# Working out each node's first attention maximum inside the attention pass

## The edit

The block of the first maxima is gone. Its VectorE instructions become a function that runs at the head of VectorE's program in the pass itself, and its two loads of the attention vector go to the head of SyncE's. The scratch tile `tmp` is now allocated for the whole pass. There is no new wait between engines.

```diff
-        att = sb("att", [P, F])
-        with nc.sbuf_tensor(name + "_tmp", [P, UN, F], F32) as tmp, nc.Block() as block:
-            parts = att[:].rearrange("p (h c) -> p h c", h=GAT_HEADS)
-            @block.sync
-            def _(sp):
-                for h in range(GAT_HEADS):
-                    sp.dma_start(parts[:, h, 0:C], att_w[h:h + 1, :].to_broadcast([P, C])).then_inc(loaded, 16)
-            @block.vector
-            def _(ve):
-                v = nc.vector
...
+        att, tmp = sb("att", [P, F]), sb("tmp", [P, UN, F])
+        parts = att[:].rearrange("p (h c) -> p h c", h=GAT_HEADS)
+        def first_tops(ve):
+            v = nc.vector
...
+            v.tensor_scalar(parts[:, :, 0:C], parts[:, :, 0:C], 1.0 - SLOPE, None, ALU.mult).then_inc(init, 1)
+            ve.wait_ge(init, 1)
+            with ve.Fori(0, T // UN) as i:
+                lk = link(ve, init, i, 3, 1)
+                five = lambda b: b[:, bass.ds(i * UN, UN), :]
+                lk(v.tensor_tensor(tmp[:], five(acc), five(nxr), ALU.max))
+                lk(v.tensor_tensor(tmp[:], tmp[:], att[:].unsqueeze(1).to_broadcast([P, UN, F]), ALU.mult))
+                lk(v.tensor_reduce(five(g.top).rearrange("p t h -> p (t h)"), tmp[:].rearrange("p t (h c) -> p (t h) c", c=C + 3), AX, ALU.add))
...
         @block.sync
         def _(sp):
+            for h in range(GAT_HEADS):
+                sp.dma_start(parts[:, h, 0:C], att_w[h:h + 1, :].to_broadcast([P, C])).then_inc(loaded, 16)
             if mixer:
                 mixer.load(sp)
             half_lists(sp, c, g, idx, tno, got, listed, mixed)
...
         @block.vector
         def _(ve):
             v = nc.vector
+            first_tops(ve)
```

More of the change, by code:

```diff
@@ new lines, in gat @@
+        att, tmp = sb("att", [P, F]), sb("tmp", [P, UN, F])
+        parts = att[:].rearrange("p (h c) -> p h c", h=GAT_HEADS)
+        def first_tops(ve):
+            v = nc.vector
+            v.memset(parts[:, :, C:C + 1], 1.0 - SLOPE)
+            v.memset(parts[:, :, C + 1:C + 2], 0.0)
+            v.memset(parts[:, :, C + 2:C + 3], 1.0)
+            v.memset(acc[:, T, :], 0.0)
+            v.memset(nxr[:, T, :], 0.0)
+            v.memset(g.top[:, T, :], 0.0)
+            ve.wait_ge(loaded, 16 * GAT_HEADS)
+            v.tensor_scalar(parts[:, :, 0:C], parts[:, :, 0:C], 1.0 - SLOPE, None, ALU.mult).then_inc(init, 1)
[6 more added lines that the diff above has]
+                lk(v.tensor_reduce(five(g.top).rearrange("p t h -> p (t h)"), tmp[:].rearrange("p t (h c) -> p (t h) c", c=C + 3), AX, ALU.add))
```

## What the kernel has to compute

```python
def gatv2_conv(x, src, dst, Wl, Wr, att, b, heads, c_out):
    n = x.shape[0]
    xl = (x @ Wl).reshape(n, heads, c_out)
    xr = (x @ Wr).reshape(n, heads, c_out)
    e = jax.nn.leaky_relu(xl[src] + xr[dst], NEG_SLOPE)
    logit = jnp.einsum('ehc,hc->eh', e, att)
    m = jax.ops.segment_max(logit, dst, num_segments=n)
    a = jnp.exp(logit - m[dst])
    denom = jax.ops.segment_sum(a, dst, num_segments=n)
    alpha = a / denom[dst]
    out = jax.ops.segment_sum(alpha[:, :, None] * xl[src], dst, num_segments=n)
    return out.reshape(n, heads * c_out) + b
```

## Baseline

| | before |
|---|---|
| median of 3 runs | 4449.49 us (4444.69 to 4450.95) |
| profiled execution | 4442.55 us, span 4440.7 us |
| busy: PE, DVE, ACT, POOL | 2613.3, 2202.6, 1061.2, 2411.5 us |
| 480 gathers of the first pass (L2071, table_l) | 482.3 us, mean 1005 ns; idle before them 197.6 us, of which 140.8 us issue and 30.2 us the first list |
| 480 gathers of the second pass (L2071, table_g) | 510.8 us, mean 1064 ns; idle before them 184.0 us, of which 145.9 us issue and 38.1 us the first list |
| a gather of the second pass with no long VectorE operation beside it | 0.94 us |
| VectorE's wait for gathers in a step of the second pass | some 2.2 us in 5.3 us |

### One profiled run, no edit

One profiled execution on the slowest core, in us unless ns is written; L12 is line 12 of the kernel. 1 busy time (PEld: TensorE's weight loads), 2 busy tenths in 40 slices (PEclk: granted clock), 3 DMA queues, 4 the chain that ended last, 5 costly groups with the idle time before them and its releaser, 6 DMA issues. The chain is left out here.

```text
span 4440.7 us, 61291 instructions
## 1 busy us (share of the span) xinstructions
PE 2613.3 (59%) x12706; PEld 2230.2 (50%) x12706; DVE 2202.6 (50%) x8788; ACT 1061.2 (24%) x3826; POOL 2411.5 (54%) x2443
## 2 busy tenths in 40 slices
PE   0148888239999981718992354653425555532683
PEld 0036666229999981718992243533313343322583
DVE  3457667434444443421225467677447676672122
ACT  0001111002222220101111243443314444430231
POOL 2557777747666664041111577677447777733223
PEclk9566666575555555859996675565667767665897
DMA  7533333323322333014462222222223333321544
GB/s 186 105 82 99 100 99 98 103 59 92 82 82 81 78 88 72 0 58 154 135 204 87 40 56 49 45 55 52 43 61 97 100 98 100 98 44 46 144 129 138
DMA packets 256631, 392.60 MB, mean 88 GB/s; under 512 B 94092, under 2 KB 172962, under 8 KB 256512
## 3 DMA queue, kind: packets, MB, share of 16 engines
q0 software_dynamic: 104928, 271.85, 24.0%
q1 hardware_dynamic: 88714, 73.40, 5.7%
q10 hardware_dynamic: 62870, 46.17, 4.1%
HBM read 331.09 MB, written 60.12 MB: 88 GB/s over the span
## 5 line engine op out<-in xcount | busy, mean ns | idle before, releaser
L2161 PE MATMUL g_ps<-g_scaled,ident 128*128 128x132 f32 (+1 forms) x1920 | 608.8, 487 | 687.1 <-ACT g_scaled L2147 687.1
L2161 PEld LDWEIGHTS g_ps<-g_scaled,ident 128*128 128x128 f32 x1920 | 450.7, 288 | 860.9 <-ACT g_scaled L2147 603.4
L808 POOL DMA_INDIRECT sage_rows<-table_y,sage_idx x480 | 492.2, 1025 | 254.0 <-issue 138.6
L2071 POOL DMA_INDIRECT g_rows<-table_g,g_idx x480 | 510.8, 1064 | 184.0 <-issue 145.9
L2071 POOL DMA_INDIRECT g_rows<-table_l,g_idx x480 | 482.3, 1005 | 197.6 <-issue 140.8
L808 POOL DMA_INDIRECT sage_rows<-table_x,sage_idx x480 | 488.2, 1017 | 175.0 <-issue 132.2
L2147 ACT ACTIVATE g_scaled<-g_rows,g_weight 128x66 f32<-128x66 f32 (+1 forms) x1920 | 535.1, 361 | 0.2
L1144 PEld LDWEIGHTS qf_y<-mix,qf_featT 128*128 128x128 f32 (+1 forms) x2000 | 448.2, 333 | 0.0
L1144 PE MATMUL qf_y<-mix,qf_featT 128*128 128x33 f32 (+1 forms) x2000 | 435.2, 390 | 0.0
L2088 DVE CUSTOM_DVE_ANT_0 g_junk<-g_mix,g_att 128x67 f32<-128x67 f32 (+1 forms) x1920 | 387.0, 257 | 0.4 <-issue 0.2
L2099 DVE TENSOR_TENSOR g_mix<-g_rows,xr 128x536 f32<-128x536 f32 (+1 forms) x240 | 236.1, 984 | 297.0 <-DMA g_rows<-table_g,g_idx 160.7
(11 more groups left out here) (485 smaller groups left out, 3867.0 us busy)
## 6 DMA issues: line engine op xcount, KB each, us to landing
e_wi<-in_L_ffn_w_dram SPq DMA_DIRECT2D x52, 512.0 KB, 4.6
e_xin<-sorted ACTq DMA_DIRECT2D x116, 129.0 KB, 2.3
e_wo<-in_L_ffn_w_dram SPq DMA_DIRECT2D x26, 512.0 KB, 4.3
e_wi<-in_L_ffn_W_dram SPq DMA_DIRECT2D x17, 512.0 KB
e_wo<-in_L_ffn_W_dram SPq DMA_DIRECT2D x17, 512.0 KB
sorted<-clear_zero ACTq DMA_DIRECT2D x1, 8448.0 KB
sage_rows<-table_x,sage_idx POOLq DMA_INDIRECT x480
sage_rows<-table_y,sage_idx POOLq DMA_INDIRECT x480, 2.8
```

The costliest lines, as they stand in the source:

```text
L808: nc.gpsimd.indirect_dma_start(rows_[:, q % SAGE_RING, u, :], None, table, bass.IndirectOffsetOnAxis(ap=idx[:, q // 4, k:k + 1], axis=0)). ...
L2071: nc.gpsimd.indirect_dma_start(rows_[:, q, u, :], None, table, bass.IndirectOffsetOnAxis(ap=idx[:, q // 4, k:k + 1], axis=0)).then_inc(gat ...
L2161: last = nc.tensor.matmul(ps[k % BANKS][:, 0:W], c.ident[:], scaled[:, k % 2, u, :], start=(u == 0), stop=(u == GROUP - 1))
```

## Measured

Run time went down by 0.93%.

With the change the kernel takes 4406.09 us (median of 4 runs, 4403.72 to 4408.36) against 4447.21 us (median of 4) before: 41.1 us less, a ratio of 0.9907 (95% interval 0.9890 to 0.9924).

A forecast was written before the change was run, and what follows sets the result against it. The prediction took GpSimd to bound the kernel where the change acts, in both attention passes. Gathers 48.9 us earlier, less 7.5 us of contention, gave 41.4 us net: 4408 us, between 4398 and 4424.

The forecast's parts named there:

- GpSimd's issue of gathers bounds both attention passes: Both attention passes, 480 gathers each: an earlier first gather brings the end of the pass forward by nearly as much.
- this stall: First pass: GpSimd waits 20.8 us for ScalarE in one stall, when VectorE's side work has let the eight-slot ring fill.
- The gross term: Head of both passes: without the block and barrier, SyncE's loads go 19.0 and 29.9 us earlier, together 48.9 us.
- The contention term: Gathers beside the first maxima: about 0.3 us lost on each of some 25 overlapping operations, 7.5 us.
- VectorE's late start is made good before the ring of eight slots fills: Both passes: VectorE mixes a few gathers late but idles about 2.2 us per 5.3 us step, so catches up.
- The strongest case against: Maxima: GpSimd shut out, about 10 us won; VectorE's thirty long operations slowed some 12 us: about 4452 us; slower 0.02.

## Review

### Why the prediction was right

- It said that GpSimd's issue of gathers bounds both attention passes, so that an earlier first gather moves the end of the pass by nearly as much. That is the main cause of the gain: counted from the head of each pass (the start of the load of the attention vector), the first gathers leave 18.8 and 28.9 us earlier (47.7 us in all), and the last ones 18.9 and 21.6 us earlier, 40.5 us, of the 41.1 us by which the time fell (4447.21 to 4406.09). With the gathers alone held back until the maxima were done, and all else as in the change, the kernel took 4435.38 us against 4442.07 before on the same chip, so 6.7 us were left.
- In one stretch of the first pass GpSimd does not set the pace. It waits up to 20.8 us for a slot of the ring while VectorE waits 21.8 us for matrix products of the other attention, before and after alike. The prediction named this stall but not why the lead would outlast it. It does because these products move with the gathers: they began 294.4 us after the head before and 275.8 after, 18.6 us earlier.
- The gross term, 19.0 + 29.9 = 48.9 us, was read from SyncE's instructions in the trace before: from the end of the attention vector's load to the first load that stood behind the barrier. It came out as 18.8 + 28.9 = 47.7. In the second pass SyncE issued the list 0.9 us later than the sum had assumed.
- The contention term, 7.5 us, came out as 7.2 (47.7 - 40.5), but that is luck, for it was built from the wrong parts. It put 0.3 us on each of some 25 long VectorE operations, from a gather that took 1.27 us where a lone one takes 0.94. In the trace before, that gather (3284.58 to 3285.85) began when a 1.25 us operation had only 0.45 us left to run:

```profile
3283.78 1.25 DVE L2099 TENSOR_TENSOR g_mix<-g_rows,xr 128x1048 f32<-128x1048 f32 x1 [10.53 <-DMA g_rows<-table_g,g_idx]
```

- What the traces show in its place: a gather that begins beside a VectorE TENSOR_TENSOR on two tensors in SBUF ends about 0.82 us after that operation, here 0.82 us after 3285.03. So the price depends on how much of the operation is left. In the loop of the maxima in the second pass a gather takes 2.09 us beside the first TENSOR_TENSOR of a turn, 1.25 beside the second and 0.95 beside the TENSOR_REDUCE: 1.5 us a turn, or 0.5 us an operation. In the trace before, a gather beside a 3.49 us TENSOR_TENSOR took 3.88 us, so the rule could have been read there. The total fits because the second pass lost 7.3 us and the first in the end nothing.
- It is the two SBUF tensors that count, not a busy VectorE. With the loop made of TENSOR_REDUCE operations, as long and as many, each gather beside it took at most 1.0 us, and the 17th gather (number 16) of the second pass left 24.57 us after the head in place of 31.38. A TENSOR_TENSOR that reads one of its two tensors from PSUM held up none of 40 gathers.
- The Trainium skill, in "SBUF — State Buffer", section "SBUF: two separate sides", states that VectorE and GpSimd share a pair of ports, that whichever begins first holds it for its whole instruction while the other is blocked, and that a VectorE operation with two SBUF inputs takes it only against a GpSimd operation that reads SBUF. The trace agrees as to the gather: the one that began beside the first TENSOR_TENSOR (ending at 3238.86) ended 0.83 us after it, at 3239.69, although it takes 0.94 us alone. It does not show the reverse, a VectorE operation that waits for a gather under way: the second TENSOR_TENSOR began at 3238.90 and took its 1.52 us while that gather ran on. That a gather is an operation that reads SBUF in the page's sense no run here shows by itself.
- The first pass got back what it lost to contention, which the sum did not foresee, and what gave it back no run here isolates. Its lead over the kernel before, 18.8 us at the first gather, fell to 16.9 by gather 16, was 18.6 again at gather 192, and 18.9 at the last (of 480). The second pass kept its loss: 28.9, then 22.9, 19.8 at gather 48, by when VectorE was also catching up on its mixing, and 21.6 at the last.
- It said that VectorE's late start is made good before the ring of eight slots fills. GpSimd's wait for a free slot stayed at 27.5 us in the first pass (26.5 before) and was 0.3 us in the second. With the maxima left out, 15.6 and 25.5 us of VectorE's time, the first pass was no shorter up to gather 192, and the second was shorter by 7.4 us, about the 7.3 us that it had lost in all; so beyond what it takes from the gathers VectorE's time for the maxima is hidden.
- The passes are independent: with the second pass alone changed the kernel took 18.1 us less than before, and the first pass's last gather left at 675.50 us, as before.
- The strongest case against, that VectorE would shut GpSimd out until the maxima were done and be slowed itself, did not come. A gather was shut out until the end of a single operation, and not of the loop; and VectorE's operations took 0.86 and 1.52 us after as before, but for one of 0.92.

### What to carry to other kernels

Where one engine's issue bounds a stage, look at what stands ahead of its first instruction: work of another engine that those first instructions do not need can run beside it, and the gain is the distance between the first issues, read from the timeline, less what the two engines take from each other. Price that by the operation and by what is left of it: here a gather that began beside a VectorE operation on two SBUF tensors ended some 0.8 us after that operation, which stretched it by 0.3 to 1.15 us in this loop and to some 4 us beside an operation of 3.5, while operations that read one SBUF tensor stretched it by nothing. Take the price from a pair of rows in which nearly the whole operation was still to run. A ring that is deep enough lets the late engine catch up; the wait for a free slot shows whether it did.

### What was not expected of the hardware

A gather that begins beside a VectorE operation on two SBUF tensors does not take a fixed share longer: it ends 0.81 to 0.87 us after that operation, whether the operation lasts 0.7 or 3.5 us, and it does not wait for the next one that follows 0.04 us behind. In the traces before and after the change this held for all 359 gathers that began more than 0.04 us into such a TENSOR_TENSOR with at least 0.2 us of it left; 14 that began within 0.03 us of its start took 0.94 to 0.95 us.

In the first pass the other attention has one burst of matrix products, two for each of 25 tiles, after 11.5 us in which TensorE worked for some 2 us. In five traces (the kernel before, the change, the change with its gathers held back, the change in the second pass alone, and the change with a loop of TENSOR_REDUCE operations) the granted clock was 0.50 (1.2 GHz) over the whole burst, and VectorE waited 21.8 or 21.9 us for it. In the trace of the change without the maxima the clock rose to 2.4 GHz some 2 us into the burst: the mean of a 28 us window around it was 0.80, the wait 12.2 us, and the stretch between gathers 192 and 216 took 43.3 us in place of 54.3. Ahead of the burst the gathers of that kernel and of the change agree to 0.4 us, so the traces show no cause in the edit; whether the edit or chance raised the clock stays open. These 11 us are larger than what was left to explain there: a median alone would have given them to the maxima. The 41.1 us of the change owe nothing to it in the traces kept, as the burst ran at 1.2 GHz both before and after.
